# Layer 2 of a CIN tower: z read out of PSUM by VectorE, and one whole group turned into a split one

**Trace summary.** How to read it: one execution, slowest core, us unless ns; L and a number is a source line. 1 busy time by engine, 2 the same in 40 slices (tenths; PEclk the granted TensorE clock), 3 DMA queues, 4 the chain that set the end, 5 groups by cost and what they waited for, 6 DMA issues and landing times.

```text
span 2500.2 us, 31925 instructions
## 1 busy us (share of the span) xinstructions
PE 2412.0 (96%) x8832; PEld 1593.4 (64%) x8832; DVE 2282.4 (91%) x2074; ACT 1321.8 (53%) x1568; POOL 2137.7 (85%) x1303
## 2 busy tenths in 40 slices
PE   0799999999999999999999999999999999999998
PEld 0466666666666666666666666666666666666665
DVE  1699899898989989899898989989899898989986
ACT  1355555555555555555555555555555555555543
POOL 6899899898989989899898989989899898987654
PEclk9999999999999999999999999999999999999999
DMA  3745655554645636655555645635555555645631
GB/s 96 250 154 217 221 184 184 207 202 182 235 152 204 231 136 220 220 180 188 205 203 183 235 152 204 231 134 221 217 184 187 208 199 184 235 149 205 229 127 73
DMA packets 119943, 476.77 MB, mean 191 GB/s; under 512 B 22997, under 2 KB 55398, under 8 KB 79659
## 3 DMA queue, kind: packets, MB, share of 16 engines
q1 hardware_dynamic: 90784, 466.64, 50.3%
q0 software_dynamic: 19968, 5.15, 2.0%
q10 hardware_dynamic: 9163, 4.64, 0.7%
HBM read 468.55 MB, written 7.74 MB: 190 GB/s over the span
## 4 chain that ended last, share of the span: by engine, by line
PE 93%; POOL 4%; issue 1%; DVE 1%; DMA 1%; ACT 0%; POOLq 0%; DVEq 0%
PE z_bank L892 36%; PE z_bank L905 17%; PE z_bank L868 17%; PE z_bank L907 16%; POOL gathered_x L436 3%; PE xk L860 2%; PE side L924 2%; PE side L932 1%; POOL product_lo L444 1%; PE side L850 1%; PE xk L857 1%; DVE products L741 1%; DMA x_bcast<-x0t_scratch 0%; PE side L939 0%; DMA ids_all<-in_ids 0%
## 5 line engine op out<-in xcount | busy, mean ns | idle before, releaser
L444 POOL TENSOR_TENSOR product_lo<-products,product_hi 128x1024 fp32r<-128x1024 f32 (+1 forms) x640 | 1523.5, 2396 | 197.1 <-ACT product_hi L581 184.0
L741 DVE TENSOR_TENSOR products<-xk,x_bcast 128x1024 f32<-128x1024 f32 x1024 | 1210.2, 1216 | 15.5 <-PE xk L860 7.6
L581 ACT CAST product_hi<-products 128x1024 fp32r<-128x1024 f32 (+1 forms) x640 | 672.1, 1050 | 762.0 <-DVE products L741 742.2
L892 PE MATMUL z_bank<-products,w_whole 128*128 128x512 f32 (+1 forms) x2176 | 1026.7, 594 | 3.0 <-DVE products L741 3.0
L905 PE MATMUL z_bank<-product_hi,w_hi 128*128 128x512 f32 (+1 forms) x1920 | 826.9, 442 | 18.1 <-ACT product_hi L581 18.1
L436 POOL DMA_INDIRECT gathered_x<-in_tbl,ids_now x624 | 608.2, 975 | 143.6 <-issue 127.8
L868 PE MATMUL z_bank<-product_lo,w_hi 128*128 128x512 f32 (+1 forms) x1920 | 726.1, 459 | 0.3
L907 PE MATMUL z_bank<-product_hi,w_lo 128*128 128x512 f32 (+1 forms) x1792 | 702.9, 392 | 0.0
L892 PEld LDWEIGHTS z_bank<-products,w_whole 128*128 128x128 f32 (+1 forms) x2176 | 407.4, 189 | 309.9 <-issue 263.8
L868 PEld LDWEIGHTS z_bank<-product_lo,w_hi 128*128 128x128 f32 (+1 forms) x1920 | 360.7, 189 | 208.8 <-issue 152.6
L905 PEld LDWEIGHTS z_bank<-product_hi,w_hi 128*128 128x128 f32 (+1 forms) x1920 | 361.7, 188 | 147.2 <-issue 65.3
(11 more groups left out here) (41 smaller groups left out, 698.3 us busy)
## 6 DMA issues: line engine op xcount, KB each, us to landing
x_bcast<-x0t_scratch SPq DMA_DIRECT2D x256, 1024.0 KB, 5.7
x_pair<-x0t_scratch SPq DMA_DIRECT2D x64, 1638.0 KB
x_bcast<-x0t_scratch SPq DMA_DIRECT2D x64, 768.0 KB, 4.8
x_bcast<-x0t_scratch SPq DMA_DIRECT2D x64, 256.0 KB, 4.7
x_stack<-x0t_scratch SPq DMA_DIRECT2D x64, 234.0 KB
gathered_x<-in_tbl,ids_now POOLq DMA_INDIRECT x624, 3.5
x0t_scratch<-x0t SPq DMA_DIRECT2D x16, 256.0 KB
x0t_scratch<-x0t SPq DMA_DIRECT2D x16, 160.0 KB
```

The source lines that it names most:

```text
L444: nc.gpsimd.tensor_tensor(product_lo[0:r, at, 0:group.n, :], product_of(i, group, group.c, group.n), product_hi[0:r, at, 0:group.n, :].bit ...
L581: nc.scalar.copy(product_hi[0:r, at, 0:group.n, :], product_of(i, group, group.c, group.n))\
L741: last = nc.vector.tensor_tensor(product_of(i, group, c, n), a.unsqueeze(1).broadcast_to([r, n, COLS]), b, ALU.mult)
L892: last = nc.tensor.matmul(z_now, w_whole[0:r, place[which, c], :], product_of(i, group, c, 1)[:, 0, :], start=(c == 0), stop=(ends and lat ...
```

**Old kernel.**

| | before |
|---|---|
| time, median of 3 | 2503.79 us |
| time of the profiled execution | 2502.06 us |
| its span | 2500.2 us |
| TensorE matmul busy | 2412.0 us (96%), and 2000.00 of the 2000 us from 300 to 2300 |
| VectorE busy | 2282.4 us (91%) |
| GpSimd busy | 2137.7 us (85%) |
| ScalarE busy | 1321.8 us (53%) |
| granted TensorE clock | 0.998 |
| chain that ended last | PE 93%, POOL 4%, issue 1%, DVE 1%, DMA 1% |
| ScalarE cast of a group, mean | 1050 ns from SBUF, 1015 ns from PSUM |
| ScalarE read of layer 2's z, mean | 681 ns |
| GpSimd low part, mean | 2396 ns |

**Task.**

```python
x0 = xk = e                                   # e: (2048, 39, 16), gathered rows
for idx, (W, b) in enumerate(params):         # three layers of 128 outputs
    z = relu(einsum('bhd,bkd,hks->bsd', x0, xk, W) + b[None, :, None])
    if idx != 2:
        xk = z[:, :64, :]; direct.append(z[:, 64:, :])
    else:
        direct.append(z)
logit = sum(concatenate(direct, axis=1), axis=-1)        # (2048, 256)
h = concatenate([logit, dense_ctx], axis=1)
h = maximum(h @ W_top1 + b_top1, 0); h = maximum(h @ W_top2 + b_top2, 0)
y = h @ W_top3
```

**Patch.** Layer 2's pattern of groups becomes VGNGVGNGVG: group 0, whole before, and groups 4 and 8 are now split with VectorE's low part, groups 2 and 6 are whole. Layer 2's z is no longer read by ScalarE into SBUF and then added by VectorE: VectorE takes max(z, -b) out of PSUM and adds it to the block's sum in one instruction, and 4b once for each block. Product slots are counted over the groups that use one (all but "V"), and the slots for high and low parts start anew with each block, as 64 splits in a block are no multiple of 6.

```diff
-KINDS = {0: "GVNN", 1: "NGVGNGVGNN", 2: "NGVGNGVGNG"}
+KINDS = {0: "GVNN", 1: "NGVGNGVGNN", 2: "VGNGVGNGVG"}
...
-assert BLOCK_GROUPS % SLOTS == 0 and BLOCK_SPLITS % PARTS == 0
+START_HELD, BLOCK_HELD = len(START[0][0].holders), len(BLOCK[0][0].holders)
+assert BLOCK_HELD % SLOTS == 0 and BLOCK_SPLITS >= 2 * PARTS
...
 def slot(i, group):
-    return (group.number if i is None else START_GROUPS + group.number) % SLOTS
+    return (group.held if i is None else START_HELD + group.held) % SLOTS
 
 def part_slot(i, group):
-    return (group.split if i is None else START_SPLITS + group.split) % PARTS
+    return PARTS - START_SPLITS + group.split if i is None else group.split % PARTS
 
 def slot_before(i, group):
-    at = group.number
-    while True:
-        at -= SLOTS
...
-        if before.kind != ON_VECTOR:
-            return where, before
+    at = group.held - SLOTS
+    if at >= 0:
+        return i, group.holders[at]
+    if i is None or is_first(i) and -at > START_HELD:
+        return None, None
+    if is_first(i):
+        return None, START[0][0].holders[at]
+    return i - 1, BLOCK[0][0].holders[at]
 
 def splits_before(i, group):
...
-    return number(i - 1, BLOCK[0][0].splits[at])
+    used = group.split + (BLOCK_SPLITS - 1 - group.split) // PARTS * PARTS
+    return number(i - 1, BLOCK[0][0].splits[used])
...
-            def direct_all(i, q, contracted):
-                act.wait_ge(product_used, contracted)
...
-                to = block_sum_2 if q == 0 else direct_2
-                nc.scalar.activation(to[:, :], z_of(q)[:, :], ACT.Relu, bias=bias[2][:])\
-                    .then_inc(z_evac[2], 1)
...
-            def sum_2(i, q):
-                dve.wait_ge(z_evac[2], TILES * i + q + 1)
-                nc.vector.tensor_add(block_sum_2[:, :], block_sum_2[:, :], direct_2[:, :]).then_inc(summed_2, 1)
+            def take_z2(i, q, contracted):
+                dve.wait_ge(product_used, contracted)
+                if q == 0:
+                    if is_first(i):
+                        dve.wait_ge(lifts_ready, 2)
+                    else:
+                        dve.wait_ge(logits_ready, i)
+                    done = nc.vector.tensor_scalar(block_sum_2[:, :], z_of(q)[:, :], floor_2[:, :], lifted_2[:, :],
+                                                   ALU.max, ALU.add)
+                else:
+                    dve.wait_ge(z_evac[2], TILES * i + q)
+                    done = nc.vector.scalar_tensor_tensor(block_sum_2[:, :], z_of(q)[:, :], floor_2[:, :],
+                                                          block_sum_2[:, :], ALU.max, ALU.add)
+                done.then_inc(z_evac[2], 1)
...
                     make(i, first_layer, tile)
+                    if not (first and q == 0):
+                        take_z2(i if q > 0 else i - 1, (q - 1) % TILES, number(i, first_layer[0]))
                     if next_zeroth:
...
                         make(i, next_zeroth)
-                    if q > 1:
-                        sum_2(i, q - 1)
-                    elif q == 0 and not first:
-                        sum_2(i - 1, TILES - 1)
+                    if q == 0 and not first:
                         logits(i - 1)
```

More of the change, by code:

```diff
@@ L64 @@
 STORES = 16 * 3
-SUMS_2 = TILES - 1
 def first_field(k):
@@ L78, with __init__ @@
 class Group:
-    def __init__(self, layer, g, number, split, part):
+    def __init__(self, layer, g, number, split, part, held):
         chunks = PAIR_CHUNKS if layer == 0 else CHUNKS
@@ L85, in __init__ @@
         self.kind = KINDS[layer][g]
-        self.number, self.split, self.part = number, split, part
+        self.number, self.split, self.part, self.held = number, split, part, held
         self.same_rows = rows(layer, self.c) == rows(layer, self.c + self.n - 1)
 def stretch(layers):
-    out, number, split, part = [], 0, 0, {ON_VECTOR: 0, ON_POOL: 0, WHOLE: 0}
+    out, number, split, part, held = [], 0, 0, {ON_VECTOR: 0, ON_POOL: 0, WHOLE: 0}, 0
     for layer in layers:
@@ L95, in stretch @@
         for g, kind in enumerate(KINDS[layer]):
-            out[-1].append(Group(layer, g, number, split, part[kind]))
-            number, split = number + 1, split + (kind != WHOLE)
+            out[-1].append(Group(layer, g, number, split, part[kind], held))
+            number, split, held = number + 1, split + (kind != WHOLE), held + (kind != ON_VECTOR)
             part[kind] += 1
     for group in (g for layer in out for g in layer):
-        group.all = [g for layer in out for g in layer]
+        group.holders = [g for layer in out for g in layer if g.kind != ON_VECTOR]
         group.splits = [g for layer in out for g in layer if g.kind != WHOLE]
@@ L164, in splits_before @@
     if is_first(i):
-        start = START[0][0].splits
-        return number(None, start[at]) if -at <= len(start) else None
-    return number(i - 1, BLOCK[0][0].splits[at])
+        at += START_SPLITS
+        return number(None, START[0][0].splits[at]) if at >= 0 else None
+    used = group.split + (BLOCK_SPLITS - 1 - group.split) // PARTS * PARTS
+    return number(i - 1, BLOCK[0][0].splits[used])
 LAYER_GROUPS = {0: START[0], 1: BLOCK[0], 2: BLOCK[2]}
@@ L259, in build @@
         direct_10 = sb("direct_10", [P, 2, COLS])
-        direct_2 = sb("direct_2", [P, COLS])
+        floor_2 = sb("floor_2", [P, 1])
+        lifted_2 = sb("lifted_2", [P, 1])
         block_sum_10 = sb("block_sum_10", [P, COLS])
@@ L331, in build @@
         summed_10 = sem("summed_10")
-        summed_2 = sem("summed_2")
+        lifts_ready = sem("lifts_ready")
         logits_ready = sem("logits_ready")
@@ L661, in before_first @@
                             stack(tile + 1)
-                        if not (first and q == 0):
-                            direct_all(i if q > 0 else i - 1, (q - 1) % TILES, number(i, first_layer[0]))
                         if q == 1 and not first:
@@ L698, in _ @@
             work(BLOCKS - 1, last=True)
-            direct_all(BLOCKS - 1, TILES - 1, number(BLOCKS - 1, LAST[-1][-1]) + 1)
             evac_h1(BLOCKS - 1, BLOCKS)
@@ L722, in _ @@
             last.then_inc(w_made, 1)
+            dve.wait_ge(bias_loaded, 16 * 3)
+            nc.vector.tensor_scalar(floor_2[:, :], bias[2][:, :], -1.0, 0.0, ALU.mult, ALU.add).then_inc(lifts_ready, 1)
+            nc.vector.tensor_scalar(lifted_2[:, :], bias[2][:, :], float(TILES), 0.0, ALU.mult, ALU.add)\
+                .then_inc(lifts_ready, 1)
             def multiply(i, group):
-                at, before = slot_before(i, group)
                 if group.kind == ON_VECTOR:
@@ L729, in multiply @@
                         dve.wait_ge(lo_ready[ON_VECTOR], part_number(i, group))
-                elif before is not None:
+                elif slot_before(i, group)[1] is not None:
+                    at, before = slot_before(i, group)
                     if before.kind == WHOLE:
@@ L784, in sum_10 @@
                     .then_inc(summed_10, 2 if q == 1 else 1)
-            def sum_2(i, q):
-                dve.wait_ge(z_evac[2], TILES * i + q + 1)
-                nc.vector.tensor_add(block_sum_2[:, :], block_sum_2[:, :], direct_2[:, :]).then_inc(summed_2, 1)
+            def take_z2(i, q, contracted):
[12 more added lines that the diff above has]
+                done.then_inc(z_evac[2], 1)
             def logits(i):
                 dve.wait_ge(summed_10, TILES * (i + 1))
-                dve.wait_ge(summed_2, SUMS_2 * (i + 1))
+                dve.wait_ge(z_evac[2], TILES * (i + 1))
                 if not is_first(i):
@@ L830, in _ @@
             work(BLOCKS - 1, last=True)
-            sum_2(BLOCKS - 1, TILES - 1)
+            take_z2(BLOCKS - 1, TILES - 1, number(BLOCKS - 1, LAST[-1][-1]) + 1)
             logits(BLOCKS - 1)
```

**Effect.** The edit cost 1.3% of the run time.

The change made the kernel slower: 2538.7 us, median of 4 runs (2538.03 to 2540.45), against 2503.77 us before in the same comparison. The ratio is 1.0134, 95% interval 1.0122 to 1.0146: about 35 us more, where 18 us less had been forecast. In the comparisons of the experiments the kernel before measured 2505.9 and 2505.5 us, so times from different comparisons can be set against each other to about 2 us.

The account below looks back on a forecast made before the run. TensorE was taken to bound the kernel: 22 us less from split groups and 1 us less at the end gave about 2481 us; 5 us given back to layer 2 order stalls made 2486 us, range 2475 to 2500.

Parts of the forecast that it names:

- What a split group saves: TensorE, layer 2: one group per tile turns from whole (1.72 us) to split (1.37 us), 22 us less over 64 tiles.
- VectorE does not become the bound: VectorE's load: added low parts and z passes, less the dropped additions, make 23 us more on 2282.
- VectorE takes z for less than the additions cost: VectorE, layer 2's z: 64 passes of about 0.65 us (42 us) replace 48 additions of 1896 ns (91 us).
- Group 4's cast is a near thing: ScalarE, layer 2: now-split group 4 is ready about 9.85 us after the first product's start, wanted by TensorE at about 9.8.
- the 0.47 us turn: Layer 2's start: 0.47 us of the first product's 4.6 us lead on TensorE, a turn only some tiles have.
- GpSimd can be late for the last low pass: End of layer 2: group 7's product 1.1 us later, a gather in between; 5 us together with group 4's cast.
- The strongest way to slower: GpSimd's last low part and group 4's cast stall every tile 0.5 us, block starts 0.3 us sixteen times: about 2518 us.

**Why the prediction was wrong.**

The main cause of the measured 35 us more is that the new order of groups in layer 2 makes TensorE wait for GpSimd's last low parts, 41 us by the trace, where the saved matmuls give back only about 20. With GpSimd's gathers left out of the loop, all other work as in the change, the kernel took 2496.9 us in place of 2538.7.

- **What a split group saves** was put at 0.35 us a tile, 22 us in all. Right in kind, a little large: where nothing waits, layer 2 fell from 14.80 to 14.52 us, 0.28 x 64 = 18 us. Without the gathers in the loop, and with groups 4 and 5 cast ahead of the read of z, the kernel took 2484.2 us, 0.9911 of before, near the 2481 us that the prediction gave for the matmuls alone; a block took 149.02 us in place of 150.04, with 0.24 us of waits left in layer 2, which makes about 20 us in 16 blocks.
- **VectorE does not become the bound**: right. Its busy time grew by 32 us (23 forecast). In the run that took 2484.2 us it was busy for 1931 of 2000 us and held TensorE up nowhere that the waits show. ScalarE did have the room in time that was forecast (53% busy before and after), but not in order, as the next points show.
- **VectorE takes z for less than the additions cost**: right. With only VectorE's read of z put in, the kernel took 0.9982 of before (0.9971 to 0.9993).
- **Group 4's cast is a near thing** (ready at 9.85 us after layer 2's first product, wanted at 9.8): the right place, and mis-sized. The cast was ready at 9.7 us in tile 2, but the lead of VectorE's first product on TensorE was 4.13 us there (the prediction's 4.6 without the 0.47 us turn), so it was wanted at 9.54; and in tile 1, which has the longer lead, ScalarE also copies a transposed tile (0.59 us) ahead of the cast. TensorE waited 0.32 to 0.44 us in three tiles of four, 19 us by the trace and 13 us by the two runs without gathers, 2496.9 us with ScalarE's order of the change and 2484.2 with groups 4 and 5 cast first.
- **GpSimd can be late for the last low pass**, as group 7's product comes 1.1 us later and a gather stands in between: the right place, named and then not worked out. This is the step that failed: "I put 5 us on both together", this and group 4's cast. The measured size is 0.75 to 0.91 us in three tiles of four, 41 us. For tile 2 the rows before had the sum: group 7's product 1.1 us later, the end of the layer reached 0.3 us sooner, against a slack of 0.24 us before (low part at 1250.45 us, used at 1250.69). 1.1 + 0.3 - 0.24 gives 1.16 us of lateness at the last group, of which group 4's wait, by holding TensorE up earlier, hides 0.3 to 0.4. In three tiles of four that is 48 x 1.16 = 56 us for both places together, against 60 measured. In tiles 1 and 3 the size is the same and the path another, which the prediction did not have: GpSimd is late from group 5 on. In tile 1 group 5's cast ended 6.83 us after layer 2's first matmul in place of 4.60 (medians), 1.3 us of it because group 3's cast comes later, behind VectorE's new low part, and 0.9 because group 4's new cast stands in front. GpSimd then came from group 5 at 9.31, when group 7's cast had been done at 9.22, and with the gather between them it began group 7 at 10.45 in place of 7.67.
- **The strongest way to slower** put the two at 0.5 us in every tile and 0.3 us more at block starts, 2518 us. The waits were 1.2 us in three tiles of four and none in the other, tile 0, where the MLP's matmuls give the feeders 2.6 us; and block starts cost nothing: layer 1 of tile 0 lasts 14.97 us against 14.98 before, with high and low slots coming back after four splits. The new slots are also in the run that took 2484.2 us, so they are not the cause.

Nor are the waits independent of each other. Letting ScalarE cast group 4 before it reads z took the wait away there and left the time where it was (2541.0 us): the next cast waited instead, and the last low part was late all the same. Moving the gathers of two groups elsewhere gave back 22 us (2516.5 us), not 36, as low parts in tile 3 then came late; both edits together took 2521.7 us. Not tried: the same groups in another order, or group 5 cast ahead of the read of z with the gathers in place. Putting the low part ahead of group 7 behind it would by the trace give little by itself, an estimate of at most 0.1 us a tile: GpSimd came free from group 5 only at 9.31, 9.53 and 9.63 us in tiles 1, 2 and 3, with group 7's cast done at 9.22, 9.60 and 9.71. How much of the 41 us VectorE's and ScalarE's order could give back is therefore open, and so is how much of it is GpSimd's load; shown is that TensorE waits for GpSimd, and that these waits go when GpSimd has no gathers to make.

**What to carry to other kernels.**

When TensorE never waits, a feeder's busy share says nothing about how near it is to being late: read, for the last operand of each stage, when it was ready and when it was used, and compare that slack with what the change delays. GpSimd was 85% busy before and 84% after, and its slack of 0.1 to 0.7 us, read tile by tile, was the number that decided. Taking work from TensorE also shortens everyone's deadline, so the saving is itself a part of the lateness; and a wait taken away at one group can return at the next, as each engine works in a fixed order. Where two paths end within 0.1 us of each other, as group 5's and group 7's did here, shortening one of them gives nothing.

**What the runs showed of the hardware.**

TensorE's busy share hid the loss. Matmuls start 0.23 us apart and are recorded as 0.39 us long, so that in the records a wait of up to 0.16 us leaves no idle time, and each longer one shows 0.16 us short: from 300 to 2300 us the page's view gives 22.7 us idle, while 3.77 us a block is some 49 us over that stretch (13 blocks). TensorE's share of the span was 96% in both kernels. The distance between starts is what tells. The Trainium skill's "Perfetto Trace Analysis", section "Identifying the Most-Contended Engine", says that matmul busy is no good measure of how close a kernel is to its limit; this trace agrees, with 96% on either side of a 1.34% loss.

VectorE's old addition of two SBUF operands took 1896 ns on average for 512 columns, where the same form took 692 ns at other times. Of its 48 records 43 lie over a low part of GpSimd, which reads SBUF too, with a mean of 2.04 us; the other 5 took 0.69 us, as did the 28 additions of the same form that lie over a gather alone. One of the 43 in the timeline, the low part first:

```profile
1228.30 2.36 POOL L444 TENSOR_TENSOR product_lo<-products,product_hi 117x1024 fp32r<-117x1024 f32 x1
```

```profile
1228.55 2.67 DVE L788 TENSOR_TENSOR block_sum<-block_sum,direct 128x512 f32<-128x512 f32 x1
```

The Trainium skill's "SBUF — State Buffer", section "SBUF: two separate sides", says that a VectorE operation with two SBUF inputs and a GpSimd operation that reads SBUF block each other for the whole instruction. The trace agrees: 1230.66, GpSimd's end, is 0.56 us ahead of VectorE's end at 1231.22. With one operand in PSUM instead, in the kernel that has only VectorE's read of z, the sum took 742 ns, though 47 of its 48 records lie over a low part too:

```profile
L788 DVE SCALAR_TENSOR_TENSOR block_sum<-z_bank,floor,block_sum 128x512 f32<-128x512 f32 x48 | 35.6, 742 | 4.4 <-PE z_bank L869 4.4
```
